# A graph attention stage with its order of work changed on TensorE, VectorE, ScalarE and GpSimd

## The chip, the cores and the metric

The kernel runs on one core of one Trainium2 chip. The metric is device time in microseconds (us), the median of several executions, lower is better. The profile and its trace come from one more execution of the same program.

## The reference

Four graph layers over 206250 edges and 6250 nodes, each a residual step on a 160-wide node state (64 scalars, 32 vectors of 3 components). The change touches only the second layer, the attention. Cut to what matters:

```python
msg = (node @ W_src)[src] + (node @ W_dst)[dst]          # scalars and vectors
w1 = rbf @ W_rbf
m1_s, m1_v = _cg_tp(msg_s, msg_v, y0, y1, w1...)         # products with the edge's direction
a = leaky(m1_s @ W_alpha) summed with alpha_dot over 16  # one score per edge and head, 4 heads
amax = segment_max(a, dst); ex = exp(a - amax[dst])
alpha = ex / segment_sum(ex, dst)[dst]
val_s, val_v = m1_s @ Ws_val, m1_v @ Wv_val
val_v = val_v * sigmoid(val_s @ Wg); val_s = sigmoid(val_s)
h = (_cg_tp(val_s, val_v, y0, y1, w2...)) @ W_vlin        # "products", scaled by the direction, summed
agg = segment_sum(alpha * h, dst)
```

The edges are sorted by target node and grouped, so that each group of 512 edges (4 tiles of 128) belongs to one block of 128 nodes.

## The kernel before

The program runs its phases one after another: sorting of the edges, one phase of edges for each layer, node phases between them. The attention phase (lines 1566 to 1958) handles 452 groups of 512 edges, numbered m. Each engine runs its own list of stages in every slot m of a software pipeline (`pipeline`, line 1362): a stage written `(k, f)` does f for group m + k. The engines run free of each other and meet in semaphores; each engine's own list is done strictly in its written order, so a wait in one stage holds all that stands behind it on that engine.

The lists before are, for slot m:

- TensorE (line 1957): spread_scores(m), radial(m+1), products tiles 0 and 1 (m), scores(m), products tiles 2 and 3 (m), values(m+1), sums(m).
- VectorE (line 1813): merge(m-1), maxima(m), message(m+1), combine(m), activated(m+1).
- ScalarE (line 1872): same_t(m+1), factor(m), bring tiles 0 and 1, exps(m), bring tiles 2 and 3, values(m+1).
- GpSimd (line 1688): ends(m+2), eight indirect DMAs that gather the two ends of the edges, then send2(m), two or three indirect DMAs for a later layer.
- SyncE (line 1655): record load for m+3 (waits for combine of m-1), row and radial features for m+2, load2, store.

The work of a group, in the order of its data: `radial` (L1894) writes the edge weights into the four PSUM banks of the tile `front`. `message` makes the comparison tiles (L1734 other_node, L1736 same_node), adds the two gathered ends (L1740), and multiplies with the front banks (L1747 to L1761; done when `m1_done` rises). TensorE's `values` turns these messages (sixteen transposes, L1935, into front banks 2 and 3, each copied out by ScalarE, L1859, before the bank is used again), then computes alpha and values (L1938), the gate (L1941) and the vector values (L1945). ScalarE copies and squashes them (L1862 to L1870), VectorE's `activated` makes the leaky scores (L1800) and the gated vectors (L1805). `spread_scores` (L1885) spreads the scores of the four heads over the partitions into the four PSUM banks `back0` to `back3`; VectorE's `maxima` (L1719) takes each head's maximum. `products` (L1910, L1911) reuses back banks 0 and 1, tile by tile, and ScalarE brings each tile to SBUF (`bring`, L1845 to L1849). `scores` (L1921, L1922) are sixteen small matmuls of four columns. VectorE's `combine` scales the products (L1768, 2560 elements a partition), adds them in halves (L1775, L1780), and weights them (L1785 to L1791); TensorE's `sums` (L1953) adds them up by node into back bank 3; `merge` (L1705) adds the old sum.

Two orders of before matter below. `sums(m)` stands last on TensorE and `merge` first on VectorE, and `spread_scores` waits for `merged` since it writes back bank 3:

```python
after(pe, merged, m)
for h in range(H):
    ...
    nc.tensor.matmul(B[h][:, :], e.ad[r, :], lk[r, c, :], start=True, stop=True)
```

Of the kernel before, what the change touches and what calls it, by code (L numbers as in the profile page):

```python
# [12 lines left out]
P = 128  # L13
G = 4
S, V = 64, 32
# [7 lines left out]
NO_SCORE = -3.0e38  # L23
C3, C6 = 3.0 ** -0.5, 6.0 ** -0.5
# [252 lines left out]
def bucket_phase(nc, e):  # L277
# [12 lines left out]
    with ExitStack() as ctx:  # L290
# [106 lines left out]
        def _(dve):  # L397
# [90 lines left out]
            nc.vector.tensor_scalar(e.lane_col[:, :], part_i[:, :], float(P), None, ALU.add)  # L488
# [1077 lines left out]
def attention_phase(nc, e, edge_macros, macros):  # L1566
# [7 lines left out]
    with ExitStack() as ctx:  # L1574
# [3 lines left out]
        def ps(name, cols=512):  # L1578
# [7 lines left out]
        msg, xs = sb("msg", [P, G, DX]), sb("weighted_s", [P, G, S])  # L1586
# [7 lines left out]
        eq = sb("same_node", [P, 2, G, P])  # L1594
# [16 lines left out]
        (pool_passed, dve_passed, cmp_done, eqT_done, msg_done, w1_done, f1_chain, m1_done, T_done, evac, al_done, vv_done,  # L1611
         gate_done, raw_done, tv_done, vst_done, tg_done, cd_done, spread_done, max_done, old_done, diff_done,
         dd_done, ex_done, fac_done, pk_done, z_copied, back_chain, pp_done, sums_done, merged, start_done) = (
             sem(n) for n in (
                 "pool_passed", "dve_passed", "compared", "same_T_made", "msg_made", "w1_made", "front_chain", "m1_made",
                 "m1_turned", "m1_copied", "alpha_val_made", "vv_made", "gate_made", "raw_copied", "tanh_made",
                 "gated_s_made", "tanh_gate_made", "activated", "scores_spread", "max_made", "old_max_made",
# [4 lines left out]
        def bank(k):  # L1622
            return F[:, 512 * k:512 * k + 512]

# [4 lines left out]
        def _(sp):  # L1629
# [31 lines left out]
        def _(pool):  # L1661
# [24 lines left out]
            pipeline(pool, macros, (2, ends), (0, send2), depth=U)  # L1686
# [12 lines left out]
        def _(dve):  # L1699
# [7 lines left out]
            def maxima(b, i):  # L1707
# [5 lines left out]
                                        ALU.mult, ALU.add).then_inc(old_done, 1)  # L1713
                dve.wait_ge(old_done, m + 1)
                for h in range(H):
# [3 lines left out]
                    nc.vector.tensor_tensor_reduce(junk[:, h % 2, :], B[h][:, :], other[:, c, :], 1.0,  # L1719
                                                   old[:, h:h + 1], ALU.add, ALU.max,  # L1720
# [6 lines left out]
            def message(b, i):  # L1727
                m, c, q = U * i + b, b % 2, (U // 2) * i + b // 2
                dve.wait_ge(row_loaded[c], 16 * (q + 1))
                dve.wait_ge(rec_loaded[b], 16 * (i + 1))  # L1730
                after(dve, sums_done, m - 1)
                after(dve, dd_done, m - 1)
                after(dve, eqT_done, m - 1)
# [82 lines left out]
        def _(act):  # L1816
# [19 lines left out]
            def bring(tiles):  # L1836
                def f(b, i):
                    m, c, q = U * i + b, b % 2, (U // 2) * i + b // 2
                    for t in tiles:
                        act.wait_ge(pk_done, 4 * m + t + 1)  # L1840
                        if t == 0:
                            after(act, back_chain, 4 * (m - 1) + 3)
# [33 lines left out]
        def _(pe):  # L1876
# [48 lines left out]
            def values(b, i):  # L1925
# [3 lines left out]
                for k in range(4):  # L1929
                    if k >= 2:  # L1930
                        pe.wait_ge(evac, 4 * m + k - 1)
# [163 lines left out]
```

## Time and profile before

| what | us |
|---|---|
| median of 3 runs | 24083.94 (24039.05 to 24131.3) |
| the profiled execution | 24100.77 |
| its span on the core | 24099.0 |
| attention phase, first to last slot start | 7493.9 to 16646.9 |
| busy over the span: TensorE matmul, VectorE, ScalarE, GpSimd | 17192.1, 16273.5, 6807.0, 13836.8 |

The profile gives for each engine its busy time, for each line of the kernel the instructions and their mean length, and what each engine waited for. A timeline lists instructions in order of time. TensorE's busy time counts overlapping matmuls once, up to the modelled end of each. The granted clock is TensorE's, 1.0 for 2.4 GHz and 0.5 for 1.2 GHz; a value between them is a mean over a stretch with both.

### The profile page before, as it was taken

The page shows a single profiled execution, that of the slowest core. Times are in us where ns is not written, and L with a number is a line of the kernel's source. Part 1 is how long each engine was busy: PE and PEld are TensorE (multiplying, and loading weights), DVE is VectorE, ACT ScalarE, POOL GpSimd, SP SyncE. Part 2 cuts the span into 40 slices and gives each one's busy share as a digit, 9 for nine tenths or more (in the row PEclk, how much of TensorE's full clock was granted, in tenths as well). Part 3 has the DMA queues.
Part 4 walks back from the last instruction along what each step waited for, and adds up shares of the span by engine and source line. Part 5 has one row for each costly group of instructions (what it writes and reads, how often), then busy time and mean ns, then how long its engine had stood idle before and what let it go on. Part 6 is the DMA issues. An engine that isn't in the chain of part 4 may idle for free. (4 is left out here: it accounts for less than half of the span.)

```text
span 24099.0 us, 288131 instructions
## 1 busy us (share of the span) xinstructions
PE 17192.1 (71%) x71478; PEld 11468.0 (48%) x71478; DVE 16273.5 (68%) x29765; ACT 6807.0 (28%) x21710; POOL 13836.8 (57%) x12485
## 2 busy tenths in 40 slices
PE   3000077777767888888888888887888867777776
PEld 1000044444544555555555555554555555555665
DVE  4400766666646888888888888887555546664777
ACT  0000011111112444444444444443444422222111
POOL 0777556555634666666666656665777757775000
PEclk9999988888867888888888888887999989998666
DMA  3111033333332223232232222232555554444000
GB/s 151 43 50 54 18 101 98 98 98 98 98 73 75 77 79 80 78 80 77 78 80 76 77 74 77 77 80 70 141 144 143 144 118 116 115 115 105 8 8 9
DMA packets 1677627, 2038.34 MB, mean 85 GB/s; under 512 B 738646, under 2 KB 1178186, under 8 KB 1666966
## 3 DMA queue, kind: packets, MB, share of 16 engines
q0 software_dynamic: 550672, 962.87, 17.5%
q1 hardware_dynamic: 1106630, 999.26, 13.3%
q10 hardware_dynamic: 20160, 74.11, 0.8%
q8 instruction: 92, 1.51, 0.0%
q14 instruction: 73, 0.60, 0.0%
HBM read 1376.36 MB, written 658.69 MB: 84 GB/s over the span
## 5 line engine op out<-in xcount | busy, mean ns | idle before, releaser
L1672 POOL DMA_INDIRECT att_from_src<-table_src,att_records x1808 | 2282.1, 1262 | 2624.3 <-DVE att_msg L1740 1674.1
L1447 POOL DMA_INDIRECT rad_gathered<-table,rad_records x1808 | 1797.2, 994 | 1669.9 <-DMA rad_records<-records 1067.8
L1672 POOL DMA_INDIRECT att_from_dst<-table_dst,att_records x1808 | 2343.4, 1296 | 550.9 <-issue 550.6
L660 PE MATMUL lin_total<-lin_terms,lin_same_node 128*128 128x320 f32 x7232 | 2107.7, 449 | 418.7 <-issue 280.1
L776 PE MATMUL mes_total<-mes_terms,mes_same_node 128*128 128x272 f32 x7232 | 1871.6, 416 | 623.8 <-DVE mes_terms L740 622.1
L603 POOL DMA_INDIRECT lin_gathered<-table,lin_records x1808 | 1919.1, 1061 | 607.6 <-issue 511.3
L713 POOL DMA_INDIRECT mes_terms<-h,mes_records x1808 | 1891.2, 1046 | 608.1 <-issue 517.2
L374 POOL DMA_INDIRECT records<-bucket_records,bucket_place_i x1616 | 1717.3, 1063 | 685.8 <-issue 492.4
L660 PEld LDWEIGHTS lin_total<-lin_terms,lin_same_node 128*128 128x128 f32 x7232 | 1391.8, 196 | 1134.5 <-issue 545.1
L776 PEld LDWEIGHTS mes_total<-mes_terms,mes_same_node 128*128 128x128 f32 x7232 | 1414.5, 200 | 1080.7 <-DVE mes_terms L740 613.4
L1911 PE MATMUL att_back<-value_v,att_gated_v 96*128 96x384 f32 x3616 | 1865.3, 604 | 0.0
L1719 DVE CUSTOM_DVE_ANT_0 att_masked<-att_back,att_other_node,att_old_max 128x512 f32<-128x512 f32 x1808 | 1250.0, 748 | 594.7 <-PE att_back L1885 594.5
L385 PE MATMUL bucket_total<-bucket_ones,bucket_counts 128*49 128x1 f32 x4 | 0.6, 226 | 2238.2 <-DVE bucket_junk L416 2238.2
L645 ACT ACTIVATE lin_terms<-lin_gathered,lin_records 128x160 f32<-128x160 f32 x3616 | 1201.1, 414 | 1314.2 <-DMA lin_gathered<-table,lin_records 1244.4
L1768 DVE TENSOR_TENSOR att_products<-att_products,att_records 128x2560 f32<-128x2560 f32 x452 | 1277.0, 2825 | 288.4 <-ACT att_products L1849 286.8
L1559 PE MATMUL rad_total<-rad_messages,rad_same_node 128*128 128x384 f32 x3616 | 1433.9, 545 | 2.0 <-DVE rad_messages L1498 2.0
L1894 PE MATMUL att_front<-w_rbf,att_rbf 80*128 80x384 f32 x3616 | 1342.7, 517 | 17.4 <-DMA att_rbf<-features_ordered 16.4
L1681 POOL DMA_INDIRECT records<-att_records x1130 | 1138.6, 1008 | 344.5 <-issue 340.3
L1821 ACT ACTIVATE att_same_node_T<-att_other_node 128x512 f32<-128x512 f32 x452 | 284.9, 630 | 3631.2 <-DVE att_same_node L1736 3631.2
L1520 ACT COPY rad_turned<-rad_turned 108x512 f32<-108x512 f32 x452 | 264.5, 585 | 3650.8 <-PE rad_turned L1537 3648.9
L1859 ACT COPY att_m_T<-att_front 128x512 f32<-128x512 f32 (+1 forms) x1808 | 1030.2, 585 | 758.2 <-PE att_front L1935 754.5
L620 DVE TENSOR_TENSOR lin_terms<-lin_gathered,lin_records 128x640 f32<-128x640 f32 x904 | 706.3, 823 | 718.1 <-DMA lin_gathered<-table,lin_records 717.3
(314 smaller groups left out, 40495.2 us busy)
## 6 DMA issues: line engine op xcount, KB each, us to landing
sums<-lin_sums SPq DMA_DIRECT2D x452, 320.0 KB
sums<-mes_sums SPq DMA_DIRECT2D x452, 272.0 KB
att_row<-features_ordered SPq DMA_DIRECT2D x452, 256.0 KB
sums<-rad_sums SPq DMA_DIRECT2D x452, 192.0 KB
features_ordered<-rad_turned SPq DMA_DIRECT2D x452, 166.0 KB
att_rbf<-features_ordered SPq DMA_DIRECT2D x452, 160.0 KB
rad_records<-records SPq DMA_DIRECT2D x452, 128.0 KB
att_records<-records SPq DMA_DIRECT2D x452, 128.0 KB
```

Of the source, the lines that this page charges most:

```text
L374: pool.indirect_dma_start(out=e.recs[:, :], out_offset=bass.IndirectOffsetOnAxis(ap=place_i[:, t:t + 1], axis=0), in_=rec[:, b, t - a, :], ...
L603: pool.indirect_dma_start(out=rows_g[:, b, g, :], out_offset=None, in_=e.tab2[:, :], in_offset=bass.IndirectOffsetOnAxis(ap=rec[:, b, g, S ...
L660: last = nc.tensor.matmul(total[b % 2][:, k, 0:HALF], eq[:, b % 2, g, :], terms[:, b % 2, g, 2 * k:2 * k + 2, :].rearrange("p k w -> p (k ...
L713: pool.indirect_dma_start(out=terms[:, b, g, 0:D], out_offset=None, in_=e.h3[:, :], in_offset=bass.IndirectOffsetOnAxis(ap=rec[:, b, g, SR ...
L776: last = nc.tensor.matmul(total[b % 2][:, k, 0:HALF], eq[:, b % 2, g, :], terms[:, b, g, HALF * k:HALF * k + HALF], start=g == 0, stop=g = ...
L1447: pool.indirect_dma_start(out=rows_g[:, b, g, :], out_offset=None, in_=e.tab0[:, :], in_offset=bass.IndirectOffsetOnAxis(ap=rec[:, b, g, S ...
L1559: last = nc.tensor.matmul(total[b % 2][:, 0:AW], eq[:, b % 2, g, :], mid[:, b % 2, g, :], start=g == 0, stop=g == G - 1)
L1672: pool.indirect_dma_start(out=to[:, c, g, :], out_offset=None, in_=table[:, :], in_offset=bass.IndirectOffsetOnAxis(ap=rec[:, b, g, col:co ...
L1719: nc.vector.tensor_tensor_reduce(junk[:, h % 2, :], B[h][:, :], other[:, c, :], 1.0, old[:, h:h + 1], ALU.add, ALU.max, top[:, c, h:h + 1] ...
L1768: nc.vector.tensor_tensor(zt, zt, spread(rec[:, b, :, BY:BY + 20], 3, V), ALU.mult)\
L1894: last = nc.tensor.matmul(bank(g)[:, 0:E1], rbf[:, c, g * P:(g + 1) * P], e.wrbf[:, :], start=True, stop=True)
L1911: nc.tensor.matmul(o[:, 3 * V:3 * D], vvt[:, c, tile], e.mvv[:, :], start=True, stop=True)\
```

## The change

On TensorE the list becomes: products tiles 0 and 1 (m), spread scores of heads 0 and 1 (m), products 2 and 3 (m), spread scores of heads 2 and 3 (m), turn 0 and 1 (m+1), turn 2 and 3 (m+1), values(m+1), scores(m), radial(m+2), sums(m). Scores of heads 0 and 1 go to back banks 2 and 3, those of heads 2 and 3 to front banks 0 and 1, so that they no longer share banks with the products. On VectorE: first messages(m+1), merge(m-1), last messages(m+1), old maximum(m), ends(m+2) (the same_node comparison and the sum of the gathered ends), maxima(m), scale(m), activated(m+1), half sums(m), combine(m). ScalarE: bring of all four tiles (m), values(m+1), factor, exps, same_t(m+1). The comparison other_node moves from VectorE to ScalarE as a Square with a large scale, and the maxima subtract it. GpSimd gathers three groups ahead in place of two. The tiles msg and same_node get two and four buffers. The diff, cut to its core:

```diff
-            pipeline(pool, macros, (2, ends), (0, send2), depth=U)
+            pipeline(pool, macros, (3, ends), (0, send2), depth=U)
...
+        def score_of(h):
+            return B[2 + h][:, :] if h < 2 else bank(h - 2)
...
             def load_turned(b, i):
                 m, c = U * i + b, b % 2
-                after(sp, cmp_done, m - 1)
+                after(sp, other_done, m - 1)
...
+            def maxima(b, i):
+                m, c, q = U * i + b, b % 2, (U // 2) * i + b // 2
+                dve.wait_ge(other_done, m + 1)
                 dve.wait_ge(old_done, m + 1)
                 for h in range(H):
                     dve.wait_ge(spread_done, H * m + h + 1)
...
-                    nc.vector.tensor_tensor_reduce(junk[:, h % 2, :], B[h][:, :], other[:, c, :], 1.0,
-                                                   old[:, h:h + 1], ALU.add, ALU.max,
+                    nc.vector.tensor_tensor_reduce(junk[:, h % 2, :], score_of(h), other[:, c, :], 1.0,
+                                                   old[:, h:h + 1], ALU.subtract, ALU.max,
...
-                nc.vector.tensor_scalar(other[:, c, :], row[:, c, :], e.lane_col[:, 0:1], NO_SCORE,
-                                        ALU.not_equal, ALU.mult)
...
-            pipeline(dve, macros, (-1, merge), (0, maxima), (1, message), (0, combine), (1, activated), depth=U)
+            pipeline(dve, macros, (1, first_messages), (-1, merge), (1, last_messages), (0, old_max), (2, ends),
+                     (0, maxima), (0, scale), (1, activated), (0, halves), (0, combine), depth=U)
...
+                nc.scalar.activation(other[:, c, :], row[:, c, :], ACT.Square, bias=e.lane_far[:, 0:1], scale=FAR)\
+                    .then_inc(other_done, 1)
+                act.wait_ge(other_done, m + 1)
                 after(act, dd_done, m - 1)
-                nc.scalar.activation(eq_t[:, c, :], other[:, c, :], ACT.Relu, bias=1.0).then_inc(eqT_done, 1)
+                nc.scalar.activation(eq_t[:, c, :], other[:, c, :], ACT.Relu, bias=1.0, scale=-1.0).then_inc(eqT_done, 1)
...
-            pipeline(act, macros, (1, same_t), (0, factor), (0, bring(range(0, 2))), (0, exps),
-                     (0, bring(range(2, G))), (1, values), depth=U)
+            pipeline(act, macros, (0, bring(range(G))), (1, values), (0, factor), (0, exps), (1, same_t), depth=U)
...
+            def spread_scores(pair):
+                def f(b, i):
+                    m, c, q = U * i + b, b % 2, (U // 2) * i + b // 2
+                    pe.wait_ge(lk_done, m + 1)
+                    after(pe, ex_done, m)
+                    after(pe, merged, m)
+                    if pair[0] == 2:
+                        pe.wait_ge(m1_done, min(m + 2, macros) if isinstance(m, int) else m + 2)
+                    for h in pair:
+                        r = slice(V * h, V * h + V)
+                        nc.tensor.matmul(score_of(h), e.ad[r, :], lk[r, c, :], start=True, stop=True)\
+                            .then_inc(spread_done, 1)
...
             def radial(b, i):
                 m, c, q = U * i + b, b % 2, (U // 2) * i + b // 2
                 pe.wait_ge(rbf_loaded[c], 16 * (q + 1))
-                after(pe, cd_done, 2 * m)
+                after(pe, vvt_done, m)
+                after(pe, tv_done, m)
                 after(pe, evac, 4 * m)
...
                         if t < 2:
-                            pe.wait_ge(max_done, H * m + t + 1)
+                            after(pe, z_copied, 4 * m)
...
                 pe.wait_ge(evac, 4 * m + 1)
+                after(pe, max_done, H * (m - 1) + 3)
                 nc.tensor.matmul(bank(0), e.walval[:, :], m1t[0:S + V, 0, :], start=True, stop=True)\
...
-            pipeline(pe, macros, (0, spread_scores), (1, radial), (0, products((0, 1))), (0, scores),
-                     (0, products((2, 3))), (1, values), (0, sums), depth=U)
+            pipeline(pe, macros, (0, products((0, 1))), (0, spread_scores((0, 1))), (0, products((2, 3))), (0, spread_scores((2, 3))),
+                     (1, turn((0, 1))), (1, turn((2, 3))), (1, values), (0, scores), (2, radial), (0, sums),
+                     depth=U)
```

## Rows read from the trace of the kernel before

**Rows 1.** The page: busy us of each engine; TensorE granted clock in 40 slices.

```profile
PE 17192.1 (71%) x71478; PEld 11468.0 (48%) x71478; DVE 16273.5 (68%) x29765; ACT 6807.0 (28%) x21710; POOL 13836.8 (57%) x12485
...
PEclk9999988888867888888888888887999989998666
```

**Rows 2.** One line (count, ns min/median/max, first and last start us): a slot's anchor.

```profile
L1712 DVE TENSOR_SCALAR att_old_max<-att_max,same_block,att_new_block x452: 279/283/515, 7493.9 to 16646.9; 128x4 f32<-128x4 f32 x151
```

**Rows 3.** Windows: length; busy PE, PEld, DVE, ACT, POOL; clock, DMA share, GB/s.

```profile
8237.34:8256.66 19.32, 15.60 (x82) 9.62 (x82) 17.67 (x39) 8.52 (x31) 12.98 (x11) 1.00 0.27 73
14083.42:14103.65 20.23, 18.47 (x82) 11.57 (x82) 17.55 (x38) 8.80 (x31) 10.27 (x8) 0.83 0.24 70
14056.44:14083.43 26.99, 25.05 (x82) 15.76 (x82) 17.60 (x39) 9.04 (x31) 14.27 (x13) 0.62 0.24 64
```

**Rows 4.** Timeline of VectorE, one slot: start us, length us, line, [idle before].

```profile
14015.77 0.33 DVE L1705 TENSOR_TENSOR att_sums<-att_scaled_old,att_back 128x164 f32<-128x164 f32 x1 [0.61 <-PE att_back L1953]
...
14017.62 0.75 DVE L1719 CUSTOM_DVE_ANT_0 att_masked<-att_back,att_other_node,att_old_max 128x512 f32<-128x512 f32 x1 [1.32 <-PE att_back L1885]
...
14020.85 0.49 DVE L1734 TENSOR_SCALAR att_other_node<-att_row,lane_col 128x512 f32<-128x512 f32 x1 [0.19 <-issue]
14021.25 0.69 DVE L1736 TENSOR_TENSOR att_same_node<-lane,att_records 128x512 f32<-128x512 f32 x1
...
14023.07 0.43 DVE L1747 TENSOR_TENSOR att_weighted_s<-att_front,att_msg 128x256 f32<-128x256 f32 x1
...
14024.81 0.41 DVE L1752 TENSOR_TENSOR att_m_s<-att_front,att_msg 128x256 f32<-128x256 f32 x1
...
14027.34 2.82 DVE L1768 TENSOR_TENSOR att_products<-att_products,att_records 128x2560 f32<-128x2560 f32 x1
...
14033.65 0.69 DVE L1800 SCALAR_TENSOR_TENSOR att_leaky<-att_alpha_val 128x512 f32<-128x512 f32 x1
...
14035.43 0.32 DVE L1705 TENSOR_TENSOR att_sums<-att_scaled_old,att_back 128x164 f32<-128x164 f32 x1 [0.51 <-PE att_back L1953]
```

**Rows 5.** Timeline of TensorE, the same slot at granted clock 1.0.

```profile
14014.35 1.38 PE L1953 MATMUL att_back<-att_weighted_values,att_same_node 128*128 128x164 f32 x8
14016.24 1.14 PE L1885 MATMUL att_back<-att_leaky,alpha_dot_spread 32*128 32x512 f32 x8 [0.51 <-DVE att_sums L1705]
14017.31 2.85 PE L1894 MATMUL att_front<-w_rbf,att_rbf 80*128 80x384 f32 x8
14020.00 0.36 PE L1910 MATMUL att_back<-value_s,att_gated_s 128*128 128x96 f32 x2
...
14021.74 0.28 PE L1921 MATMUL att_back<-alpha_dot_heads,att_leaky 128*128 128x4 f32 x2
...
14023.75 0.43 PE L1910 MATMUL att_back<-value_s,att_gated_s 128*128 128x96 f32 x2 [0.17 <-ACT att_products L1849]
...
14027.48 0.64 PE L1935 MATMUL att_front<-identity,att_m_s 128*96 128x128 f32 x4 [1.75 <-DVE att_m_s L1761]
...
14029.76 1.03 PE L1938 MATMUL att_front<-att_m_T,w_alpha_val 96*128 96x512 f32 x2
...
14031.58 1.06 PE L1945 MATMUL att_front<-att_m_T,w_val_v 128*32 128x512 f32 x6
```

**Rows 6.** Timeline of TensorE at granted clock 0.5.

```profile
14058.53 5.49 PE L1894 MATMUL att_front<-w_rbf,att_rbf 80*128 80x384 f32 x8
```

**Rows 7.** Windows inside rows 3's second slot: to its scores, behind, after.

```profile
14083.42:14091.00 7.58, 7.34 (x41) 5.04 (x42) 6.09 (x17) 1.82 (x9) 0.01 (x1) 1.00 0.21 70
14091.02:14097.84 6.82, 6.66 (x23) 4.52 (x24) 5.90 (x10) 3.96 (x19) 5.60 (x5) 0.50 0.24 67
14097.84:14103.65 5.81, 4.45 (x21) 2.00 (x19) 5.53 (x13) 3.00 (x6) 4.64 (x4) 1.00 0.26 71
```

**Rows 8.** Waits in the attention phase: us in total, times, longest.

```profile
POOL att_from_src L1672 <- DVE att_msg L1740: 1674.1, 352, 12.0
```

**Rows 9.** The record tile of the attention phase: from issue to landing.

```profile
DMA to landing us min/median/max: 2.6/4.2/4.8
```

More of the change, by code:

```diff
@@ L1761, in message, with scale @@
                 nc.vector.tensor_tensor(m1s[:, :, S:], dot[:], t1[:, :, 2], ALU.add).then_inc(m1_done, 1)
-            def combine(b, i):
+            def scale(b, i):
                 m, c, q = U * i + b, b % 2, (U // 2) * i + b // 2
@@ L1769, in combine, with halves @@
                     .then_inc(back_chain, 1)
+            def halves(b, i):
+                m, c, q = U * i + b, b % 2, (U // 2) * i + b // 2
+                dve.wait_ge(back_chain, 4 * m + 1)
+                nc.vector.tensor_tensor(two[:], z[:, :, 0:2], z[:, :, 2:4], ALU.add).then_inc(back_chain, 1)
+            def combine(b, i):
+                m, c, q = U * i + b, b % 2, (U // 2) * i + b // 2
                 dve.wait_ge(fac_done, m + 1)
@@ L1841, in f @@
                         if t == 0:
-                            after(act, back_chain, 4 * (m - 1) + 3)
+                            after(act, back_chain, 4 * (m - 1) + 2)
                         o = B[t % 2]
@@ L1856, in values @@
                     act.wait_ge(T_done, 4 * m + k + 1)
-                    after(act, vv_done if k else gate_done, m)
+                    after(act, vvt_done, m)
                     n = P if k else S + V
@@ L1923, in scores, with turn, f @@
                 last.then_inc(dd_done, 1)
+            def turn(ks):
+                def f(b, i):
+                    m, c, q = U * i + b, b % 2, (U // 2) * i + b // 2
+                    pe.wait_ge(m1_done, m + 1)
+                    after(pe, tg_done, m)
+                    for k in ks:
+                        if k >= 2:
+                            pe.wait_ge(evac, 4 * m + k - 1)
+                        for g in range(G):
+                            src = m1v[:, g, k - 1, :] if k else m1s[:, g, :]
+                            n = P if k else S + V
+                            last = nc.tensor.transpose(bank(2 + k % 2)[0:n, g * P:(g + 1) * P], src, e.ident[:, :])
+                        last.then_inc(T_done, 1)
+                return f
             def values(b, i):
                 m, c, q = U * i + b, b % 2, (U // 2) * i + b // 2
[L1927 to L1936 removed]
                 pe.wait_ge(evac, 4 * m + 1)
+                after(pe, max_done, H * (m - 1) + 3)
                 nc.tensor.matmul(bank(0), e.walval[:, :], m1t[0:S + V, 0, :], start=True, stop=True)\
@@ L1943, in values @@
                 pe.wait_ge(evac, 4 * m + 4)
+                after(pe, max_done, H * m)
                 for k in range(3):
```

91 lines of the change are left out of this document (40 added, 51 removed).

## The prediction

> **What bounds the kernel now.** I read the page first. No engine is full over the span, and TensorE's clock falls below full speed in most slices [rows 1], so the attention phase has to be read by its own slots. The line of the old maximum stands once in each slot: 452 starts from 7493.9 to 16646.9, so a mean slot lasts 9153.0 / 451 = 20.3 us, and the phase 9.17 ms of the 24.1 [rows 2]. Next come the windows of three slots [rows 3]. They last 19.3, 20.2 and 27.0 us at a granted clock of 1.00, 0.83 and 0.62, while VectorE works 17.6 to 17.7 us in each. So a slot is VectorE's work plus its waits for TensorE, and the waits grow when the clock falls.
>
> The timeline of VectorE shows where it waits at full clock [rows 4]. The slot from 14015.77 to 14035.43 has two stops: 1.32 us before the first maximum (spread_scores stands behind merge, which stands behind sums) and 0.51 us before the next merge (sums). That is a ring of VectorE to TensorE and back, twice, with little beside it. Split by the starts of the rows, the 19.66 us are: merge and old maximum with the stop, 1.85; maxima, 3.23; other_node, 0.40; same_node and the sum of the ends, 1.82; first products of the messages, 1.74; last ones, 2.53; scale and the rest of combine, 6.31; leaky scores and gated vectors with the second stop, 1.78.
>
> TensorE at full clock in the same slot [rows 5]: sums 1.38; spreads 1.07 (start to start); radial 2.69; two product tiles 1.74, so 0.87 each; scores 2.01 with 0.17 of waiting, so 1.85; turns with their waits for ScalarE's copies 2.28; alpha and gate 1.82; vector values about 1.0. It stands idle 1.75 us before the turns.
>
> **The change, part by part.**
> (1) other_node leaves VectorE: minus 0.40 us a slot there [rows 4]. It goes to ScalarE, busy 8.5 to 9.0 us of a slot [rows 3], as the last stage of its list. There it is hidden behind the end of combine, and nobody needs it before the next slot's maxima. Without that cover it would cost under 1 us. Square's duration isn't in the trace of the attention; I bound it between nothing and twice the 0.49 us that VectorE took, and both ends are hidden.
> (2) merge is moved behind the first products. VectorE does 1.74 us of those while TensorE does the sums, 1.38 us. The 0.51 to 0.61 us stop goes at full clock. At half clock the sums take about twice as long, and some 1.0 us of stop comes back.
> (3) The spreads no longer stand right behind merge. I walk the new lists from the start of the first products, t = 0. TensorE: sums to 1.4, products 0 and 1 to 3.2, spreads of heads 0 and 1 to 4.2 (merge is done at 2.1), products 2 and 3 to 5.9, spreads of heads 2 and 3 to 7.0 (the messages they wait for are done at 4.6), turns to 9.2, alpha and gate to 11.1, vector values to 12.0, scores to 13.9. VectorE: first products to 1.7, merge to 2.0, last products to 4.5, old maximum to 4.8, ends to 6.6, maxima to 9.8, scale to 12.5, leaky and gated to 13.8, half sums and combine to 17.4. TensorE starts radial at 13.9 and ends at 16.6, before VectorE needs it at 17.4. So the 1.32 us stop goes too. What is late next is radial, with 0.8 us to spare, then the tanh for the gated vectors, with about 1 us.
> (4) VectorE's floor is then 19.66 - 1.32 - 0.51 - 0.40 = 17.43 us.
> (5) The spreads cost more. The eight matmuls of four heads start together in two passes and take 1.07 us from the first start to radial's, though each lasts about 0.65 [rows 5]. In pairs I take the same 1.07 for each pair, so plus 1.07 us a slot on TensorE; the other bound is 0, if a pair takes half of it. The Trainium skill has this as a rule (TensorE: Matmul & The Clock Gate, "Packing small matmuls"): matmuls of 32 rows in different row groups run side by side, four of them 3.07 times as fast as in series. By that rule the pairs throw away half of the gain, which speaks against the change; the row agrees, and the sum has it already.
> TensorE's total becomes 1.38 + 4 x 0.87 + 2 x 1.07 + 2.28 + 1.82 + 1.0 + 1.85 + 2.69 = 16.6 us, of 17.4. It had idle time of about 3 us in a slot; it keeps 0.8.
> (6) GpSimd gathers three ahead, but the record load for m+3 still waits for combine of m-1. That is t = 0 of the slot, and a load of this tile lands 2.6 to 4.8 us after its issue, 4.2 in the median [rows 9], so I put the start of the gather at t = 4.5. GpSimd's own pace is the mean slot less its waits for the sum of the ends, 20.3 - 1674.1 / 452 = 16.6 us [rows 8, 2], below 17.4 by 0.8. The gather for m+3 must be there 1.3 slots after t = 0, at 22.7. I expect no wait, with little to spare. Queued behind the gather are send2 on GpSimd, which nobody here waits for, and on VectorE the maxima, which stand behind ends. On SyncE the order is kept; the row load now waits for ScalarE's comparison of the group before, which is done a slot earlier.
> (7) The double buffers, the wait counts, half sums before combine's factor and the setup column move nothing that ends last.
>
> **What the clock takes back.** At half clock radial lasts 5.49 us in place of 2.85 [rows 6, 5], so nearly double, and I take the other matmuls alike. In a common slot of before the clock is 1.00 up to the end of the scores and 0.50 for the 6.82 us behind them [rows 7], where products, the idle stop and the turns lie. That half of a stretch, 3.4 us of work, is lost to TensorE but mostly hidden now: the 0.83 slot is only 0.9 us longer than the 1.00 one [rows 3]. In the new order the cover is 0.8 us, and behind the scores stand radial, sums and products, on which VectorE waits. I price one such stretch at 1.3 (radial late alone) to 2.6 us (3.4 less the 0.8), and take 2.2, nearer to the full loss since TensorE has work ready all along. The idle stop before the turns goes, so fewer low stretches should begin: I take one in a little under half of the slots, 0.45, against about one in each now. That is a choice; the bounds are 0 and 1. The mean slot is 17.43 + 0.45 x 2.2 = 18.4 us.
>
> On the turns the Trainium skill says (TensorE: Matmul & The Clock Gate, "PE-mode transpose") that transposes don't count as busy for the clock. By it the 2.3 us of turns would be one more place where the clock falls, one more stretch in some slots, and the slot would be near 19.4. In the trace the clock is back at 1.00 right behind the stretch that holds the turns [rows 7], so I go by the trace.
>
> **Sum.** The profiled execution took 24100.8 us (24099.0 of span), 17 us over the median. Minus 452 x (20.3 - 18.4) = 859 gives 23242, and against the median some 23225. I say 23240. The likeliest case's own range is 0.2 to 0.9 stretches a slot, 17.9 to 19.4 us, so 23020 to 23690.
>
> **Rivals.**
> A. The clock hardly falls. For it: the long idle stop is gone. Against: the scores are still there, and in rows 7 the stretch begins right behind them. VectorE bounds every slot at 17.4: 24101 - 452 x 2.87 = 22800. GpSimd's 16.6 could make it 17.6 at most, 22880.
> B. TensorE becomes the bound. One low stretch in each slot, nothing hidden: 16.6 + 3.4 = 20.0, so 24101 - 452 x 0.3 = 23965, no change to speak of. For it: the clock of today is about one such stretch a slot. Against: the idle stop that opens some of them is gone.
> C. Slower. A low stretch that begins behind the scores doesn't end for radial, sums, products and spreads, and lasts until the turns of the next slot. The third slot of rows 3 is just this: it falls before the spreads and takes 27.0 us at 0.62. In the new order the price is radial +2.6, sums about +1.3, four tiles +3.4, two spreads +1.6 (a little under double), less 0.8: +8.1 over 17.4, so 25.5. It decides from a share of (20.3 - 17.4) / 8.1 = 36% of the slots on; at half of them the mean is 21.5 and the time 24101 + 452 x 1.2 = 24640. Against: in rows 7 the stretch lasts 6.82 us, not longer; and the sums are full 128-row matmuls like the turns, which may lift the clock as these do.
> D. The change does what it says but something else is late: the gather three ahead (6), or waits between the many short stages. One more microsecond a slot, 19.5: 23740.
>
> **Chances.** The forecast 0.55, A 0.17, D 0.08, B 0.08, C 0.12. The range has to leave out no more than 2 in 10: B and C, so it goes from 22800 to 23800. About 0.5%, 120 us, is what a measurement of this kernel can tell from no change. Faster: 0.55 + 0.17 + 0.08 = 0.80. Same, B: 0.08. Slower, C: 0.12.
>
> **What would show it.** The old maximum's starts give the slot: 18.4 on average, 17.4 to 17.6 where the clock is 1.00. VectorE's busy time falls to about 17.2 us a slot, its waits for spreads and sums to under 0.3 us each on average. The spreads show two pairs of about 1.07 us. If the clock is below 0.75 in most slots, C holds. If VectorE waits for radial in most slots at full clock, my walk in (3) is wrong; if it waits for the gathered ends, (6) is. If a pair of spreads takes 0.5 us, (5) was too dear and TensorE has a microsecond more to spare.

## The result, and the profile after

The changed kernel takes 23691.96 us in the median of 4 runs (23669.03 to 23699.81) against 24094.46 for the kernel before (4 runs, 24039.05 to 24131.3). The ratio is 0.983, with an interval of 0.9815 to 0.9845: 402 us or 1.7% faster. The forecast was 23240, so the direction holds, the time lies inside the range, and the gain is under half of what was forecast.

The page of the changed kernel, busy time and TensorE's granted clock in 40 slices, to be laid beside rows 1:

```profile
PE 17660.5 (75%) x71478; PEld 11576.9 (49%) x71478; DVE 16016.9 (68%) x29314; ACT 7149.3 (30%) x22162; POOL 14778.2 (62%) x12485
...
PE   3000067777777999999999999997888867777766
...
PEclk9999998888876888888888888887999989998666
```

TensorE's busy share is 9 tenths or more through the attention phase (the nines of its row), where it was mostly 8 before, and the clock is where it was. The line of the old maximum, the anchor of a slot, answers to rows 2:

```profile
L1717 DVE TENSOR_SCALAR att_old_max<-att_max,same_block,att_new_block x452: 274/281/286, 7506.4 to 16218.0; 128x4 f32<-128x4 f32 x151
```

A mean slot lasts (16218.0 - 7506.4) / 451 = 19.32 us in place of 20.29. That is 441 us over the phase, and the span as a whole is 432 us shorter (24099.0 to 23667.3), so all of the gain is here. Three windows answer to rows 3: fourteen slots on end, early in the phase, and two single slots from the middle. Columns: stretch, length, busy us of PE, PEld, DVE, ACT, POOL, clock, DMA share, GB/s.

```profile
7528.92:7767.74 238.82, 232.12 (x1149) 134.67 (x1148) 235.84 (x506) 132.33 (x448) 193.05 (x146) 1.00 0.35 91
11412.78:11432.18 19.40, 19.16 (x89) 11.29 (x87) 17.21 (x38) 10.24 (x37) 13.43 (x11) 0.91 0.31 79
11432.18:11451.55 19.37, 19.14 (x81) 11.61 (x80) 16.91 (x38) 9.32 (x32) 15.65 (x12) 0.82 0.32 87
```

The fourteen slots at clock 1.00 take 238.82 / 14 = 17.06 us each. The others, at 0.91 and 0.82, take 19.4. So the new order does what the walk said at full clock, and a little more; what it doesn't do is to run at full clock. Of the 451 slots these 14 alone were at 1.00 all through. In the phase 436 stretches at half clock begin, 297 of them 6.8 us long and 139 of them 3.4 us, and they touch the other 437 slots. The 14 slots have the same order of work as the rest, so this order doesn't bring the clock down each time; what else decides is open.

The timeline of TensorE in one of the slots at full clock answers to rows 5 (start us, length us, line; [idle before]):

```profile
7581.21 1.13 PE L1910 MATMUL att_front<-att_leaky,alpha_dot_spread 32*128 32x512 f32 x4
7582.27 0.64 PE L1963 MATMUL att_front<-identity,att_m_s 128*96 128x128 f32 x4
...
7584.56 1.02 PE L1971 MATMUL att_front<-att_m_T,w_alpha_val 96*128 96x512 f32 x2
...
7586.37 1.06 PE L1979 MATMUL att_front<-att_m_T,w_val_v 128*32 128x512 f32 x6
7587.36 0.39 PE L1948 MATMUL att_back<-alpha_dot_heads,att_leaky 128*128 128x4 f32 x2
...
7589.17 2.83 PE L1921 MATMUL att_front<-w_rbf,att_rbf 80*128 80x384 f32 x8
7592.04 1.38 PE L1987 MATMUL att_back<-att_weighted_values,att_same_node 128*128 128x164 f32 x8
7593.25 0.36 PE L1937 MATMUL att_back<-value_s,att_gated_s 128*128 128x96 f32 x2
...
7595.09 1.13 PE L1910 MATMUL att_back<-att_leaky,alpha_dot_spread 32*128 32x512 f32 x4
7596.14 0.46 PE L1937 MATMUL att_back<-value_s,att_gated_s 128*128 128x96 f32 x2
```

Read the starts. A pair of spreads takes 1.06 us to the turns and 1.05 to the next products. Scores 1.81, radial to the sums 2.87, and the only idle time shown is 0.23 us before the second turns. From the third product tile of one slot (7579.28) to that of the next (7596.14), each right behind a pair, it goes round in 16.9 us, of a slot of 17.06: TensorE is nearly full even at full clock (busy 232.12 of the 238.82 us), and so is VectorE (235.84). In a slot of the usual kind it looks like this behind the same scores:

```profile
11439.87 0.39 PE L1948 MATMUL att_back<-alpha_dot_heads,att_leaky 128*128 128x4 f32 x2
...
11441.68 4.77 PE L1921 MATMUL att_front<-w_rbf,att_rbf 80*128 80x384 f32 x8
11446.25 2.40 PE L1987 MATMUL att_back<-att_weighted_values,att_same_node 128*128 128x164 f32 x8
11448.43 0.58 PE L1937 MATMUL att_back<-value_s,att_gated_s 128*128 128x96 f32 x2
...
11449.69 0.36 PE L1937 MATMUL att_back<-value_s,att_gated_s 128*128 128x96 f32 x2
```

Radial lasts 4.77 us in place of 2.83, the sums 2.40 in place of 1.38, and the products' short matmuls go from 0.58 back to 0.36. The windows around it, up to the fall of the clock (0.7 us behind the start of radial), the stretch at half clock, and what follows:

```profile
11437.00:11442.40 5.40, 5.40 (x31) 3.02 (x29) 5.40 (x6) 3.57 (x9) 4.79 (x3) 1.00 0.20 55
11442.42:11449.22 6.80, 6.80 (x18) 4.96 (x17) 4.38 (x14) 0.97 (x2) 4.91 (x6) 0.50 0.36 102
11449.24:11453.00 3.76, 3.76 (x17) 1.93 (x16) 3.76 (x9) 1.94 (x11) 3.15 (x3) 1.00 0.44 112
```

The clock falls in radial, close behind the scores, and is up again after 6.8 us. TensorE is busy for 6.80 of 6.80 us in that stretch, and for 5.40 of 5.40 before it: no gap led to this. It is so in nearly every slot: by the trace 435 of the 436 falls lie in radial, the middle one 1.1 us behind the last score, and one lies in the scores; the clock rises again in the sums or the products. The waits, us in total, times and longest, in 7700 us of the phase (398 slots), of VectorE and then of TensorE:

```profile
DVE att_weighted_s L1754 <- PE att_front L1921: 695.5, 393, 2.6
DVE att_masked L1728 <- PE att_front L1910: 117.1, 191, 1.1
DVE att_sums L1710 <- PE att_back L1987: 92.4, 307, 0.4
DVE att_msg L1744 <- DMA att_from_dst<-table_dst,att_records: 2.3, 3, 1.3
```

```profile
PE att_front L1963 <- ACT att_m_T L1883: 92.6, 394, 0.2
PE att_back L1987 <- DVE att_weighted_values L1809: 2.0, 5, 0.6
```

VectorE now waits for radial, 695.5 / 398 = 1.7 us a slot, where it had waited for the spreads (499.8 us over the same 7700 in the trace of before), the copied products (248.9) and the sums (168.8). TensorE waits for ScalarE's copies 0.2 us a slot, and for hardly anything else.

### The profile page after: what moved, and what is told of

Read it like the earlier page. It is cut to its first block and busy times, and to the rows that moved or that the text cites. A ratio compares the mean times of both kernels' runs of the same rounds, so it can differ in the third digit from the quotient of the medians.

```text
span 23667.3 us, 289165 instructions
## 1 busy us (share of the span) xinstructions
PE 17660.5 (75%) x71478; PEld 11576.9 (49%) x71478; DVE 16016.9 (68%) x29314; ACT 7149.3 (30%) x22162; POOL 14778.2 (62%) x12485
## 3 DMA queue, kind: packets, MB, share of 16 engines
q0 software_dynamic: 550672, 962.87, 17.3%
## 5 line engine op out<-in xcount | busy, mean ns | idle before, releaser
L1677 POOL DMA_INDIRECT att_from_src<-table_src,att_records x1808 | 2519.4, 1393 | 1265.5 <-DMA att_records<-records 742.8
L1677 POOL DMA_INDIRECT att_from_dst<-table_dst,att_records x1808 | 2834.6, 1568 | 551.0 <-issue 551.0
L1921 PE MATMUL att_front<-w_rbf,att_rbf 80*128 80x384 f32 x3616 | 1906.3, 691 | 18.8 <-DMA att_rbf<-features_ordered 16.8
L1869 ACT COPY att_products<-att_back 128x384 f32<-128x384 f32 x1808 | 870.5, 481 | 3186.3 <-PE att_back L1938 3182.5
L1938 PE MATMUL att_back<-value_v,att_gated_v 96*128 96x384 f32 x3616 | 1645.2, 539 | 0.0
L1686 POOL DMA_INDIRECT records<-att_records x1130 | 1338.0, 1184 | 344.5 <-issue 342.9
L763 ACT ACTIVATE mes_terms<-mes_terms,mes_records 128x160 f32<-128x160 f32 x1808 | 625.7, 416 | 1880.3 <-DMA mes_terms<-h,mes_records 1880.3
L1987 PEld LDWEIGHTS att_back<-att_weighted_values,att_same_node 128*128 128x128 f32 x3616 | 1009.9, 326 | 284.6 <-issue 226.7
```

Source lines behind the costliest of these rows:

```text
L1677: pool.indirect_dma_start(out=to[:, c, g, :], out_offset=None, in_=table[:, :], in_offset=bass.IndirectOffsetOnAxis(ap=rec[:, b, g, col:co ...
L1686: pool.indirect_dma_start(out=e.recs2[:, :], out_offset=bass.IndirectOffsetOnAxis(ap=rec2[:, b, g, REC2:REC2 + 1].bitcast(I32), axis=0), i ...
L1921: last = nc.tensor.matmul(bank(g)[:, 0:E1], rbf[:, c, g * P:(g + 1) * P], e.wrbf[:, :], start=True, stop=True)
L1938: nc.tensor.matmul(o[:, 3 * V:3 * D], vvt[:, c, tile], e.mvv[:, :], start=True, stop=True)\
```

## Experiments

All times are medians, 3 rounds each beside the kernel before on the same chip. Slot lengths are (last start less first start) / 451 of the old maximum's line. The theory behind the first four: TensorE is full, and its clock falls in each slot because the sixteen score matmuls of four columns stand in one piece with radial behind them. The rivals: the clock gives way to the load as such, or a ring of waits makes the slot.

**Scores apart.** The changed kernel; `gate` and `vectors` are the two last parts of `values`, cut off as stages, and `scores` takes the groups it does.

```diff
-                     (1, turn((0, 1))), (1, turn((2, 3))), (1, values), (0, scores), (2, radial), (0, sums),
+                     (1, turn((0, 1))), (1, turn((2, 3))), (1, values), (0, scores((0,))), (1, gate), (0, scores((1,))),
+                     (1, vectors), (0, scores((2, 3))), (2, radial), (0, sums),
```

> The changed kernel with its sixteen score matmuls cut into three parts, one behind alpha, one behind the gate, two behind the vector values; same work, same waits. Theory 1 (the clock falls because the scores stand in one piece of 1.85 us with little work for the array, in front of radial): the half-clock stretches go or become rare, the granted clock of the attention is above 0.95, the slot goes from 19.3 to 17.1 to 17.6 us, the time to 22700 to 22950. Theory 2 (the clock gives way to the load as such, whatever stands where, since TensorE is now never idle): clock 0.87 and slot 19.3 as before, 23690. Theory 3 (the slot is long because of a ring of waits and the clock only follows): 23690 or more.

Measured: 22846.16 us, ratio to before 0.9475 (0.9452 to 0.9498). Its window over the same 7700 us, with that of the changed kernel first:

```profile
7600.00:15300.00 7700.00, 7603.26 (x32662) 4601.89 (x32660) 6772.01 (x14337) 3776.97 (x12745) 5916.78 (x4184) 0.86 0.31 82
```

```profile
7600.00:15300.00 7700.00, 7315.26 (x36209) 4344.35 (x36208) 7434.71 (x15895) 4230.52 (x14120) 6166.35 (x4637) 1.00 0.33 91
```

The clock goes from 0.86 to 1.00, with the same instructions in another order, and the slot to 17.43 us:

```profile
L1717 DVE TENSOR_SCALAR att_old_max<-att_max,same_block,att_new_block x452: 274/276/294, 7507.6 to 15370.4; 128x4 f32<-128x4 f32 x151
```

That is 846 us under the changed kernel, 1.88 us a slot. The first theory's numbers hold and both rivals fall: neither the load as such nor a ring of waits, but where the scores stand. Which property of these matmuls matters (their four columns, or something else about them) no run takes apart. What keeps the slot at 17.43 and not 17.06 is the first row of VectorE's waits, 0.57 us a slot: the vector values come 0.9 us later because two groups of scores stand before them.

```profile
DVE att_gated_v L1823 <- PE att_front L1988: 250.1, 442, 0.7
```

**More work inside, and behind.** Two kernels with the same six extra matmuls of 128 rows and 128 columns in each slot, 1.3 us of TensorE's time as planned and 1.42 by the trace of the second (11412.09 to 11413.51); their result is overwritten. In the first they stand between the groups of scores, in the second behind all sixteen.

```diff
                     last = nc.tensor.matmul(o, eq_t[:, c, tile], minus[:, c, :], start=False, stop=True)
+                    if g < G - 1:
+                        for _ in range(2):
+                            nc.tensor.matmul(B[3][:, 0:P], lk[:, c, tile], e.ident[:, :], start=True, stop=True)
                 last.then_inc(dd_done, 1)
```

> The changed kernel with six dense matmuls of 128 by 128 (their result is overwritten) put between the four groups of scores: 1.3 us more work for TensorE in every slot. Theory 1: the stretch of the scores is no longer a light one, the clock stays up, the slot is 16.9 + 1.3 = 18.2 us in place of 19.3, and the time 23150 to 23300: faster by more work. Theory 2: slot 20.6 to 20.9, time 24280 to 24400.

```diff
                 last.then_inc(dd_done, 1)
+                for _ in range(6):
+                    nc.tensor.matmul(B[3][:, 0:P], lk[:, c, tile], e.ident[:, :], start=True, stop=True)
```

> The changed kernel with the same six dense matmuls of 128 by 128 as in the filler kernel, but all behind the sixteen score matmuls in place of between them. Same added work, 1.3 us a slot. If it is the light stretch as such that lets the clock fall, the clock stays near 0.87 and the slot is 20.0 to 20.7, time 24000 to 24300. If any more dense work near the scores holds the clock up, it is as fast as the filler kernel, 23060.

Measured: 23064.39 us inside (ratio 0.9564, 0.9541 to 0.9586) and 23065.15 behind (0.9574, 0.9553 to 0.9595). The windows, inside first, and the anchor of each:

```profile
7600.00:15300.00 7700.00, 7598.97 (x40430) 4746.64 (x40428) 7246.83 (x15486) 4072.56 (x13770) 6322.88 (x4516) 1.00 0.32 88
```

```profile
7600.00:15300.00 7700.00, 7599.45 (x40261) 4755.01 (x40261) 7212.61 (x15419) 4053.51 (x13699) 6277.56 (x4496) 1.00 0.33 88
```

```profile
L1717 DVE TENSOR_SCALAR att_old_max<-att_max,same_block,att_new_block x452: 274/280/447, 7506.8 to 15583.0; 128x4 f32<-128x4 f32 x151
```

```profile
L1717 DVE TENSOR_SCALAR att_old_max<-att_max,same_block,att_new_block x452: 274/279/287, 7511.6 to 15622.0; 128x4 f32<-128x4 f32 x151
```

With 1.3 to 1.4 us more work in each slot the kernel is 628 us faster than the changed one (627 with the work behind), slots of 17.91 and 17.98 us, the clock 1.00 to two places in both. That the work between the groups makes the kernel faster was forecast, and it came out 86 us under the range; that the work behind does as well was only the rival's number. My picture, that the scores in one piece bring the clock down by themselves, is too narrow: in the second kernel they stay in one piece, with 128-row matmuls right behind them, and the clock falls in 21 of 451 slots, for 3.4 us each (with the work between the groups no fall begins in the phase). In the changed kernel what ran before nearly every fall was the scores with radial (80 rows of the array) behind them; but the 21 falls lie before radial, within 0.12 us of the scores' end, so radial isn't needed for one either. Which of the two does it, and when, stays open. The Trainium skill's rule (TensorE: Matmul & The Clock Gate, the table "Why this matters for your kernels") is to keep TensorE busy without idle gaps, so that the clock stays up. The trace shows that this wasn't enough here: in the stretches above TensorE was busy without a gap and the clock fell.

**Spreads at once.** The four heads in one group behind products 2 and 3, which takes the pairs' second 1.07 us off TensorE.

```diff
-            pipeline(pe, macros, (0, products((0, 1))), (0, spread_scores((0, 1))), (0, products((2, 3))), (0, spread_scores((2, 3))),
+            pipeline(pe, macros, (0, products((0, 1))), (0, products((2, 3))), (0, spread_scores((0, 1, 2, 3))),
```

> The changed kernel with the spreads of all four heads in one group behind products 2 and 3, in place of two pairs. Theory 1 and 2 (TensorE's work at a falling clock is the slot): TensorE loses 1.07 us of work and gets 0.2 to 0.4 us of waits for the copied products, the slot goes from 19.3 to 18.5 to 18.8, the time to 23330 to 23460. Theory 3 (a ring of waits, not TensorE's work): no change, 23690, or later maxima and 23800.

Measured: 23605.68 us, ratio 0.979 (0.9767 to 0.9814), 86 us under the changed kernel, slot 19.07. Neither number came out; VectorE's waits say why. The slot first, then the waits:

```profile
L1717 DVE TENSOR_SCALAR att_old_max<-att_max,same_block,att_new_block x452: 274/282/289, 7504.9 to 16107.8; 128x4 f32<-128x4 f32 x151
```

```profile
DVE att_masked L1728 <- PE att_front L1910: 398.9, 403, 1.9
DVE att_weighted_s L1754 <- PE att_front L1921: 314.8, 341, 1.7
```

VectorE waits less for radial (314.8 us in place of 695.5 over the same 7700 us), but 398.9 in place of 117.1 for the spreads, which now come behind all products. The pair in the middle costs TensorE a microsecond and lets the maxima begin early; given up, 0.7 of the microsecond comes back as that wait. TensorE is no longer full (busy 7364.02 of the 7700 us), and the clock still falls, in 381 slots. With the scores apart as well, by the edit of the first experiment:

> Both edits. Theory 1: with the clock up VectorE is the bound at 17.1 us and the spared microsecond on TensorE is idle time; 22650 to 22900, within 100 us of the kernel with the scores apart. If the idle time on TensorE makes the clock fall again, 23100 or more. Theory 2: like the spreads at once alone, 23400.

Measured: 22921.97 us, ratio 0.9508 (0.9485 to 0.9531), within 100 us of the scores apart, and 76 us slower than it: the microsecond on TensorE is worth nothing once the clock stays.

**other_node on VectorE again,** in the changed kernel, between maxima and scale.

```diff
+                nc.vector.tensor_scalar(other[:, c, :], row[:, c, :], e.lane_col[:, 0:1], -NO_SCORE,
+                                        ALU.not_equal, ALU.mult).then_inc(other_done, 1)
...
-                      (0, maxima), (0, scale), (1, activated), (0, halves), (0, combine), depth=U)
+                      (0, maxima), (1, compare), (0, scale), (1, activated), (0, halves), (0, combine), depth=U)
...
-                nc.scalar.activation(other[:, c, :], row[:, c, :], ACT.Square, bias=e.lane_far[:, 0:1], scale=FAR)\
-                    .then_inc(other_done, 1)
```

> The changed kernel with one part undone: other_node made by VectorE again (0.49 us, between the maxima and the scale). Theory R (in a slot with a half-clock stretch the ring is VectorE's work from the first products to the gated vectors and then radial at half clock): the 0.40 us stand in the ring, slot 19.3 to 19.7, time 23850 to 23890. Theory W (TensorE's total work is the bound, VectorE waits anyway): hidden in VectorE's waits for radial, 23690.

Measured: 23701.65 us, 0.9838 (0.9816 to 0.9859): 10 us over the changed kernel, which is nothing. The wait for radial took it up:

```profile
DVE att_weighted_s L1761 <- PE att_front L1923: 527.6, 397, 2.0
```

It was 695.5 in the same stretch of the changed kernel; 168 us less over 398 slots are 0.42 us a slot, just what was added. Theory W holds: TensorE's list, at the clock it gets, is the bound, and this part of the change is worth nothing in it. Alone in the kernel before, the same part of the change, that is the Square on ScalarE in place of the compare on VectorE:

> The kernel before with one part of the change alone: other_node made by ScalarE. VectorE's ring loses 0.40 us a slot: 23900. Rival: the 0.7 us more on ScalarE, which stand in front of factor and the copies there, come back through the products, and it is 24080 or slower.

Measured: 23811.1 us, 0.9881 (0.9862 to 0.99), 268 us faster, slot (16382.2 - 7497.1) / 451 = 19.70 us.

```profile
L1714 DVE TENSOR_SCALAR att_old_max<-att_max,same_block,att_new_block x452: 278/283/529, 7497.1 to 16382.2; 128x4 f32<-128x4 f32 x151
```

The 0.59 us a slot are more than the 0.40 of VectorE. In the trace of before 20 slots last 27 us, as the third of rows 3, and in this one 7 do; that is 13 x 6.7 / 451 = 0.19 us a slot, which would be the rest. So where VectorE's ring was the bound, this one edit brought two thirds of what the whole change brings.

**Towards a faster kernel.** Two other ways to part the scores:

```diff
-                     (1, values), (0, scores((0,))), (1, gate), (0, scores((1,))), (1, vectors), (0, scores((2, 3))), (2, radial),
+                     (1, values), (0, scores((0,))), (1, gate), (1, vectors), (0, scores((1, 2, 3))), (2, radial),
```

> Scores apart in another way: one group behind alpha, the other three in one piece behind the vector values, 1.4 us of light work. The vector values come 0.46 us earlier than in the kernel with the scores apart, whose slot is 17.4 with 0.56 us of VectorE waiting for them. If 1.4 us is short enough for the clock, the slot is 17.0 to 17.2 and the time 22660 to 22750; if not, the clock falls in many slots and the time is 23000 to 23500.

```diff
-                     (1, values), (0, scores((0,))), (1, gate), (0, scores((1,))), (1, vectors), (0, scores((2, 3))), (2, radial),
+                     (1, values), (0, scores((0,))), (1, gate), (1, vectors), (0, scores((1, 2))), (2, radial((0, 1))),
+                     (0, scores((3,))), (2, radial((2, 3))),
```

> Scores apart: one group behind alpha, two behind the vector values, the last between the halves of radial. No light stretch over 0.93 us, the vector values 0.46 us earlier. The clock stays up; slot 17.0 to 17.3, time 22660 to 22790. Rival: radial ends 0.46 us later and the exponentials too, and VectorE waits for these in place of the vector values: 17.4, 22850.

Measured: 22869.87 (0.9496, 0.9475 to 0.9516) and 22839.56 us (0.948, 0.946 to 0.9501). The second is the fastest of all by its median, and not told apart from the scores apart (22846.16). The forecast of 17.0 to 17.3 us a slot holds where the clock stays up (medians 17.15 and 17.07 us) and misses on average (17.5). Part of it is the clock, which falls again in 57 or 58 of the 451 slots of each: in the second these 57 slots last 18.9 us at the median, which puts 0.2 us on the mean slot. The rest is mostly VectorE's wait for the gathered ends. That wait in the second, and GpSimd's lines (count, busy us, mean ns, idle before):

```profile
DVE att_msg L1744 <- DMA att_from_dst<-table_dst,att_records: 108.5, 164, 1.5
```

```profile
L1677 POOL DMA_INDIRECT att_from_src<-table_src,att_records x1761 | 2577.1, 1463 | 543.2 <-issue 540.1 <-DMA att_records<-records 3.1
L1677 POOL DMA_INDIRECT att_from_dst<-table_dst,att_records x1761 | 2536.2, 1440 | 536.7 <-issue 536.7
L1686 POOL DMA_INDIRECT records<-att_records x1102 | 1171.1, 1063 | 336.7 <-issue 306.5 <-DMA att_records<-records 30.2
```

VectorE now waits for the gathered ends, 108.5 / 440 = 0.25 us a slot, and GpSimd hardly for anything but its own issue gaps: (2577.1 + 2536.2 + 1171.1 + 543.2 + 536.7 + 336.7) us make up the 7700, so it is full. That doesn't give it a pace of its own: it is just as full in the kernels with more work for TensorE, whose slots last 17.9 and 18.0 us, with gathers of 1492 to 1540 ns. Two more kernels on top of this one:

```diff
-            pipeline(pool, macros, (3, ends), (0, send2), depth=U)
+            pipeline(pool, macros, (2, ends), (0, send2), depth=U)
```

> The kernel with the last scores inside radial (22840), with GpSimd gathering two groups ahead again in place of three. GpSimd then waits for the sum of the ends of the group before. If its 17.4 us of a slot are the bound there, every wait of it costs: a slot of 17.9 to 19, time 23050 to 23550. If the third group ahead isn't needed, 22840.

Measured: 22876.17 us, 0.9495 (0.9477 to 0.9513), which isn't told apart from 0.948 (0.946 to 0.9501). No wait of GpSimd for VectorE shows in the trace, so the third group ahead isn't needed in this kernel.

The second has other_node on VectorE again, by the edit shown above.

> The kernel with the last scores inside radial (22840), with other_node made by VectorE again. If VectorE is its bound (17.06 us of work a slot), plus 0.40 us in each slot: 23000 to 23030. If GpSimd is its bound at about 17.45 us, VectorE's 17.46 hide nearly behind it: 22840 to 22900.

Measured: 23155.81 us, 0.961 (0.9592 to 0.9629), 316 us slower and outside both numbers. The slots without a fall go from 17.28 to 17.56 us in the mean, which is the smaller part. The larger is the clock: 142 of its 451 slots have a stretch below 1.00, against 57 without the edit, and by the slots' lengths the falls put 0.6 us on the mean slot against 0.2. What brings them is only argued: the gated vectors should come later by the edit, radial waits for them, and the pause stands right behind the scores. TensorE's largest wait there, for something that the profile doesn't show, in place of 27.2 us without the edit:

```profile
PE att_front L1924 <- issue: 155.0, 286, 1.2
```

**The kernel before with its scores apart.** Same work as before; exponentials behind the copies on ScalarE.

```diff
-            pipeline(pe, macros, (0, spread_scores), (1, radial), (0, products((0, 1))), (0, scores),
-                     (0, products((2, 3))), (1, values), (0, sums), depth=U)
+            pipeline(pe, macros, (0, spread_scores), (1, radial), (0, products((0, 1))), (0, scores((0, 1))),
+                     (0, products((2,))), (0, scores((2,))), (0, products((3,))), (0, scores((3,))),
+                     (1, values), (0, sums), depth=U)
```

> The kernel before, its score matmuls cut apart: two groups behind products 0 and 1, one behind product 2, one behind product 3, and the exponentials behind the copies on ScalarE. Same work. The clock should no longer fall behind the scores; what falls in the idle stop before the turns stays, since VectorE is the bound there. Before's slots are 19.3 to 19.5 us at full clock and 20.3 on average: 19.6 to 20.1, time 23780 to 24000. Rival: with the idle stop untouched the clock falls as often as before, 24080.

Measured: 24195.16 us, 1.0043 (1.0027 to 1.0059): slower, and both expectations miss. Two slots that follow each other:

```profile
9555.73:9575.04 19.31, 15.53 (x82) 9.78 (x82) 17.46 (x38) 8.60 (x31) 12.54 (x11) 1.00 0.29 74
9575.04:9596.40 21.36, 20.07 (x82) 13.07 (x82) 17.61 (x39) 8.81 (x31) 13.96 (x13) 0.76 0.32 89
```

By the trace 176 of 451 slots run at 1.00 throughout, against 85 in the kernel before, but 175 others stand at 0.76 and last 21.6 us, and 99 have a stretch of 6.8 us. TensorE in the second of the two slots:

```profile
9581.35 0.36 PE L1923 MATMUL att_back<-att_minus_max,att_same_node_T 128*128 128x4 f32 x2
9582.50 0.51 PE L1910 MATMUL att_back<-value_s,att_gated_s 128*128 128x96 f32 x2 [0.78 <-ACT att_products L1849]
9582.80 1.54 PE L1911 MATMUL att_back<-value_v,att_gated_v 96*128 96x384 f32 x2
...
9587.41 1.07 PE L1938 MATMUL att_front<-identity,att_m_s 128*96 128x128 f32 x4
```

The edit made a new stop: behind the first two groups of scores TensorE now waits for ScalarE's copies, 359.5 us over the 7700 in place of 35.9. In this slot the clock falls at 9582.72, 0.2 us behind that stop, and 274 of the 275 falls lie in the stop or up to 2.3 us behind it. The stop before the turns isn't where they begin; in this slot it is gone. So this run doesn't test the scores apart by themselves in the old order: it parts them and puts an idle stop of 0.7 to 1.1 us beside half of them, and then the clock falls there.

In before's own slots the trace tells where the falls begin. Of 366, 283 lie in the scores (37) or in products 2 and 3 right behind them (246), 63 in the turns, behind the idle stop, and 20 in the spreads. Only the 63 have that stop close before them.

## Why the prediction was right or wrong

**The walk at full clock (3), (4): right.** Forecast 17.43, measured 17.06. Radial did end last, as the walk said. VectorE's floor was 0.37 us too dear, spread over several stages: in the slot at 7579.64 the maxima take 2.95 us for 3.23 and the ends 1.60 for 1.82, and the half sums and combine give 0.3 back. TensorE's list was put 0.3 too short, 16.6 for 16.9, so that of the 0.8 us of cover 0.2 were left.

**merge behind the first products (2): right.** At full clock the two stops of 0.5 and 1.3 us are gone; over all slots what is left of the wait for the sums is 92.4 / 398 = 0.2 us a slot.

**other_node (1): right in its mechanism, wrong in the sum.** It was hidden on ScalarE. But the 0.40 us counted in the sum only as long as VectorE is the bound, and in the slots as they are it isn't: put back, it costs nothing.

**The pairs (5): right in size,** 1.06 against 1.07. I had not seen what they buy, the early start of the maxima.

**The gather (6): no effect in this kernel,** as expected (VectorE waits 2.3 us in all for the gathered ends), but the reason was wrong. I took GpSimd's pace of 16.6 us for its own. In the changed kernel it is (7700 - 533) / 398 = 18.0 us a slot, 533 us being its wait for the record loads: the gathers take 1397 and 1572 ns in the mean, where they took 1268 and 1294 in the same stretch of before. Why they grew isn't shown.

**What the clock takes back: the step that failed.** The price of a stretch was right in size: 2.2 forecast, 19.4 less 17.06 = 2.3 measured. That is partly luck, since the cover was smaller than I had it (0.2 for 0.8 us) and the mean stretch shorter (5.7 for 6.8 us). The count was not right. I took 0.45 stretches a slot because the idle stop before the turns goes, and called it a choice. It was 436 in 451, so 0.97. Rows 7 had the answer: the stretch began right behind the scores in that slot, and the scores stayed, now with radial behind them. The whole trace of before had it too: it has 366 stretches (0.81 a slot, not one), and only 63 of them begin behind the idle stop, so that taking these away leaves 303, or 0.67 a slot. 17.43 + 0.97 x 2.2 = 19.56 would have given 24101 - 452 x 0.73 = 23770, and with the 17.06 that the walk should have had, 23600; 23692 lies between them.

**The rivals.** B (TensorE the bound, one low stretch a slot) is what happened, with a slot of 20.0 us for a measured 19.3: I let 3.4 us of work be lost to each stretch, and the mean stretch of 5.7 us at half clock loses at most 2.9. It had 0.08. C didn't happen: 3.4 or 6.8 us after its fall the clock is up again, in the sums or the products of the same slot. A is what the scores apart give, 22846 for a forecast of 22800 to 22880. The Trainium skill's rule on transposes (TensorE: Matmul & The Clock Gate, "PE-mode transpose"), weighed in the prediction, would have had the clock fall in the turns as well. None of the 436 falls of the changed kernel lies there, so going by the trace was right for it; the 63 falls that do lie in the turns of before have the idle stop in front of them as another cause.

## What to carry to other kernels

When TensorE's list is full, look at what the clock does behind its lightest work, and count over the whole trace where the stretches begin; don't assume that a full queue keeps the clock. Small matmuls can be dealt out between dense ones at little cost (0.57 us of VectorE's waits a slot in the first experiment): here the same instructions in another order gave 846 us, twice what the whole change gave. And a microsecond saved on an engine is worth what the bound of the moment makes of it: the same edit brought 268 us in the kernel before and nothing in the changed one.

## What the runs showed of the hardware

- With TensorE busy without a gap (in nearly all cases) its clock fell to 1.2 GHz in the changed kernel, 436 times in 451 slots, all but one of them in eight matmuls of 80 rows that stand behind sixteen of four columns, and was back at 2.4 GHz 3.4 or 6.8 us later. In 14 slots of the same order it didn't fall.
- The same matmuls with the sixteen small ones dealt out between larger ones kept a mean clock of 1.00 for 0.86, and brought 846 us.
- Six more 128-row matmuls in each slot made the kernel 628 us faster: between the small ones the clock never fell in the phase, behind them in 21 of 451 slots.
- An indirect DMA takes GpSimd longer to issue in the new orders of work: means of 1268 and 1294 ns before (slots of 20.3 us), 1397 and 1572 in the changed kernel (19.3), 1463 and 1440 with the last scores inside radial (17.5). VectorE's load alone doesn't explain it: the two together are longest in the changed kernel, where VectorE is busy 6772 of 7700 us, and shorter in the last, where it is busy 7450. The cause is open.
